# Moving the second mixture's first layer norm and router into the last steps of the retention stage, and leaving out the last tile's state update

### What does this kernel compute?

```python
h = _L0_tok_ref(...)                                   # dynamic convolution of the image
h = jnp.concatenate([h, _L0_txt_ref(...)], axis=1)     # and 32 text tokens: h is [4, 4128, 64]
h = h + _L0_attn_ref(_layernorm(h), ...)
h = h + _L0_ffn_ref(_layernorm(h), ...)                # first mixture of 8 experts
h = h + _L1_attn_ref(_layernorm(h), W_Q, W_K, W_V)     # retention
h = h + _L1_ffn_ref(_layernorm(h), ...)                # second mixture of 8 experts

def _L1_attn_ref(x, W_Q, W_K, W_V):
    ...
    Q = xpos_rope(x @ W_Q, downscale=False)
    K = xpos_rope(x @ W_K, downscale=True)
    V = x @ W_V
    ret = jnp.einsum('bnd,bmd->bnm', Q, K) * D[None, :, :]      # D: causal decay, 0.96875**(n - m)
    return jnp.einsum('bnm,bmv->bnv', ret, V)

def _L1_ffn_ref(x, Wg, bg, bias, W1, b1, W2, b2):
    x_flat = x.reshape(-1, D_MODEL)
    gate_logits = x_flat @ Wg + bg + bias
    topk_vals, topk_idx = jax.lax.top_k(gate_logits, TOP_K)     # TOP_K = 2
    topk_w = jax.nn.softmax(topk_vals, axis=-1)
    combine = (jax.nn.one_hot(topk_idx, NUM_EXPERTS, dtype=x.dtype) * topk_w[..., None]).sum(axis=1)
    h = jax.nn.relu(jnp.einsum('td,edh->teh', x_flat, W1) + b1)
    y = jnp.einsum('teh,ehd->ted', h, W2) + b2
    return jnp.einsum('ted,te->td', y, combine).reshape(x.shape)
```

### What was edited?

The mean, the centring and the variance of the mixture's group 0 are placed on VectorE in retention's step for group 9, the power on GpSimd there; in the step for group 10 VectorE makes the normed rows, TensorE turns them through a free part of retention's projection banks and makes the logits in bank 3. The top-two selection runs after the addition of tile 31, the weights after that of tile 32, and they are turned in bank 2. Group 1's norm follows behind. Tile 32 no longer makes the key-value product nor the state update.

```diff
@@ -468,12 +468,16 @@
+        def place(ph, g):
+
+            return 3 if ph == "x" and g == 0 else bank[ph]
+
         def logits(pe, ph, g, par):
 ...
                 for t in range(TG):
-                    dst = ps[:, bank[ph], 0:GT * E].rearrange("p (t h c e) -> p t c h e", t=TG, h=2, c=2)[:, t, c]
+                    dst = ps[:, place(ph, g), 0:GT * E].rearrange("p (t h c e) -> p t c h e", t=TG, h=2, c=2)[:, t, c]
                     mm = pe.matmul(dst, ztm[:, par, c, P * t:P * t + P], wrB[:, 0 if ph == "m" else 1, :], start=True, stop=True, skip_group_check=True)
@@ -481,7 +485,7 @@
             for t in range(TG):
-                mm = pe.transpose(ps[:, bank[ph], P * t:P * t + P], combS[:, B * t:B * t + B, :].rearrange("p b x -> p (b x)").bitcast(F32), ident[:, :])
+                mm = pe.transpose(ps[:, 2 if ph == "x" and g == 0 else bank[ph], P * t:P * t + P], combS[:, B * t:B * t + B, :].rearrange("p b x -> p (b x)").bitcast(F32), ident[:, :])
             mm.then_inc(S(ph + "ct_mm"), 1)
@@ -515,16 +519,6 @@
                 turn_comb(pe, "m", 0)
-
-        def first_pe(pe, ph):
-
-            pe.wait_ge(S("deep_ready"), 1)
-            pe.wait_ge(S(ph + "z_ready"), 1)
-            turn(pe, ph, 0, 0, 0)
-            turn(pe, ph, 0, 0, 1)
-            logits(pe, ph, 0, 0)
-            pe.wait_ge(S(ph + "lg_used"), 1)
-            turn_comb(pe, ph, 0)
@@ -654,7 +648,9 @@
-            first_pe(pe, "x")
+            turn_comb(pe, "x", 0)
+            pe.wait_ge(S("xlg_used"), 1)
+            pe.wait_ge(S("xcx_ready"), 1)
             pe.wait_ge(S("ret_added"), NT)
@@ -682,7 +678,7 @@
                 k = TG * g + t
-                if t == 2 and g + 1 < NG:
+                if t == 2:
                     pe.wait_ge(S("rzt_ready"), 2 * g + 3)
@@ -715,9 +711,24 @@
+            def turn_x(c):
+
+                k = TG * (NG - 1) + c + 1
+                if c == 0:
+                    pe.wait_ge(S("xz_ready"), 1)
+                pe.wait_ge(S("rope_read"), k + 1)
+                pe.wait_ge(S("val_ready"), k + 1)
+                z = zz[:, 0].rearrange("p (k n) -> p k n", n=P)
+                for t in range(TG):
+                    mm = pe.transpose(ps[:, t, 320:320 + P], z[:, TG * c + t, :], ident[:, :])
+                mm.then_inc(S("xtp_ready"), 1)
+
             def outputs(k, t):
-                pe.wait_ge(S("state_ready"), k + 1)
+                if k < NT - 1:
+                    pe.wait_ge(S("state_ready"), k + 1)
+                else:
+                    pe.wait_ge(S("ret_added"), NT - 1)
                 pe.wait_ge(S("pmat_ready"), k + 1)
@@ -738,15 +749,21 @@
                         outputs(TG * g + t - 1, (t - 1) % TG)
-                    key_values(g, t)
-                    if t < 2 and ahead is not None:
-                        turn(ahead, 1 - par, t)
+                    if t < TG - 1 or ahead is not None:
+                        key_values(g, t)
+                    if t < 2:
+                        if ahead is not None:
+                            turn(ahead, 1 - par, t)
+                        else:
+                            turn_x(t)
                     if t < TG - 1 or ahead is not None:
 ...
                         project(ahead, 1 - par, t - 1)
+                    elif t == 1:
+                        logits(pe, "x", 0, 0)
@@ -917,7 +934,7 @@
             v.wait_ge(S(ph + "lg_ready"), g + 1)
-            src = ps[:, bank[ph], 0:GT * E].rearrange("p (j e) -> p j e", e=E)
+            src = ps[:, place(ph, g), 0:GT * E].rearrange("p (j e) -> p j e", e=E)
             if ph == "x":
@@ -1075,11 +1092,6 @@
-            v.wait_ge(S("ret_added"), NT)
-            for _ in top_two(v, "x", 0):
-                pass
-            for _ in weights(v, "x", 0):
-                pass
             v.wait_ge(S("xzt_ready"), 1)
@@ -1133,31 +1145,53 @@
+            def x_stats():
+
+                moe_sum_v(v, "x", 0, 0)
+                v.wait_ge(S("xmean_ready"), 1)
+                v.tensor_tensor(four(cen[:, 0]), grp(0), bc(three(ln_mean[:, 0]), D), ALU.subtract).then_inc(S("xcen_ready"), 1)
+
+            def x_norm():
+
+                v.wait_ge(S("xrs_ready"), 1)
+                v.wait_ge(S("rtp_ready"), 2 * NG)
+                v.tensor_tensor(zz[:, 0].rearrange("p (k h d) -> p h k d", h=2, d=D), cen[:, 0].rearrange("p (h k d) -> p h k d", h=2, d=D),
+                                ln_rs[:, 0].rearrange("p (h k) -> p h k", h=2).unsqueeze(3).to_broadcast([P, 2, 2 * TG, D]), ALU.mult).then_inc(S("xz_ready"), 1)
+
             def step(g, par, ahead, far):
 ...
                         ln_norm(v, "r", ahead, 1 - par)
+                    if t == 0 and ahead is None:
+                        x_norm()
                     mask(g, t)
-                    if ahead is None and t == 0:
-                        v.wait_ge(S("ret_added"), 2 * TG)
-                        moe_sum_v(v, "x", 0, 0)
-                        moe_sum_v(v, "x", 1, 1)
-                    if ahead is None and t:
-                        moe_var_v(v, "x", t - 1, t - 1)
                     if t == 1 and far is not None:
                         ln_stats(v, "r", far, par)
+                    elif t == 1 and ahead is not None:
+                        x_stats()
                     if t == 2 and far is not None:
                         var(far, par)
-                    update(g, t)
+                    elif t == 2 and ahead is not None:
+                        moe_var_v(v, "x", 0, 0)
+                    if t < TG - 1 or ahead is not None:
+                        update(g, t)
 ...
             steps(v, step)
+            v.wait_ge(S("ret_mm"), NT - 1)
+            add(NT - 2)
+            for _ in top_two(v, "x", 0):
+                pass
             v.wait_ge(S("ret_mm"), NT)
             add(NT - 1)
+            for _ in weights(v, "x", 0):
+                pass
+            moe_sum_v(v, "x", 1, 1)
+            moe_var_v(v, "x", 1, 1)
@@ -1238,8 +1272,9 @@
                     s.wait_ge(S("xct_put"), 16 * (g - 1))
-                s.activation(cT[:, par, :], ps[0:32, bank["x"], 0:TW], ACT.Copy).then_inc(S("xct_ready"), 1)
-                s.activation(combT[:, par, :], ps[:, bank["x"], 0:TW], ACT.Copy).then_inc(S("xcx_ready"), 1)
+                b = 2 if g == 0 else bank["x"]
+                s.activation(cT[:, par, :], ps[0:32, b, 0:TW], ACT.Copy).then_inc(S("xct_ready"), 1)
+                s.activation(combT[:, par, :], ps[:, b, 0:TW], ACT.Copy).then_inc(S("xcx_ready"), 1)
@@ -1256,9 +1291,9 @@
         def first_s(s, ph):
-            evac_zx(s, 0, 0)
             tanh_s(s, ph, 0)
             evac_comb(s, ph, 0, 0)
+            ln_scalar(s, ph, 1, 1)
@@ -1329,6 +1364,11 @@
         def ret_s(s):
+            def evac_x(c):
+
+                s.wait_ge(S("xtp_ready"), c + 1)
+                s.activation(ztm[:, 0, c, :].rearrange("p (t n) -> p t n", t=TG), ps[:, 0:TG, 320:320 + P], ACT.Copy).then_inc(S(("rzt_ready", "xzt_ready")[c]), 1)
+
             def values(g, t):
@@ -1341,6 +1381,8 @@
                         evac_r(s, ahead, 1 - par, t)
+                    elif t < 2:
+                        evac_x(t)
                     if t < TG - 1 or ahead is not None:
@@ -1349,8 +1391,8 @@
                         ln_scalar(s, "r", far, par)
-                    if ahead is None and t < 2:
-                        ln_scalar(s, "x", t, t)
+                    elif t == 1 and ahead is not None:
+                        ln_scalar(s, "x", 0, 0)
@@ -1400,17 +1442,14 @@
                         ln_pool(p, "r", far, par)
-                    if ahead is None and t == 1:
-                        p.wait_ge(S("rz_ready"), NG)
-                        for n in range(2):
-                            moe_center_p(p, "x", n, n)
-            
+                    elif t == 2 and ahead is not None:
+                        ln_pool(p, "x", 0, 0)
 ...
             p.wait_ge(S("rtp_ready"), 2 * NG)
-            for n in range(2):
-                moe_norm_p(p, "x", n, n)
+            moe_center_p(p, "x", 1, 1)
+            moe_norm_p(p, "x", 1, 1)
```

### What did one profiled run look like?

How to read it: one execution, slowest core, us unless ns; L and a number is a source line. 1 busy time by engine, 2 the same in 40 slices (tenths; PEclk the granted TensorE clock), 3 DMA queues, 4 the chain that set the end, 5 groups by cost and what they waited for, 6 DMA issues and landing times. The chain is left out here.

```text
span 1146.1 us, 18059 instructions
## 1 busy us (share of the span) xinstructions
PE 991.8 (87%) x7193; PEld 591.2 (52%) x7193; DVE 742.1 (65%) x1368; ACT 439.8 (38%) x640; POOL 254.3 (22%) x174
## 2 busy tenths in 40 slices
PE   2689967599999988999998799999659999999996
PEld 0234445377777754545453477777524444444443
DVE  1799869644444557676767488887546666676652
ACT  1010035323333344454544232322126665565653
POOL 1000024134444351000001144443402212221100
PEclk9799989899999999999999899999769999999998
DMA  8876030000000000000000000010045555585554
GB/s 186 196 160 132 0 87 1 0 4 1 1 1 1 1 28 1 1 1 1 1 1 1 14 29 15 29 29 15 1 112 114 119 129 128 126 183 125 127 122 105
DMA packets 42180, 66.70 MB, mean 58 GB/s; under 512 B 30801, under 2 KB 32817, under 8 KB 40305
## 3 DMA queue, kind: packets, MB, share of 16 engines
q1 hardware_dynamic: 41600, 64.89, 25.3%
q10 hardware_dynamic: 432, 0.59, 0.2%
q0 software_dynamic: 64, 0.07, 0.0%
HBM read 60.14 MB, written 5.36 MB: 57 GB/s over the span
## 5 line engine op out<-in xcount | busy, mean ns | idle before, releaser
L417 POOL TENSOR_TENSOR ln_rs<-ln_ve,nhalf 128x12 f32<-128x12 f32 x44 | 101.4, 2304 | 326.3 <-DVE ln_ve L374 227.8
L1308 ACT ACTIVATE hc<-ps 128x768 f32<-128x768 f32 x176 | 133.0, 807 | 80.5 <-PE ps L611 80.3
L611 PE MATMUL ps<-zc,gw1x 64*64 64x384 f32 x1408 | 133.0, 493 | 9.5 <-DVE zc L1044 9.5
L1044 DVE SCALAR_TENSOR_TENSOR zc<-ztm,cS 128x768 f32<-128x768 f32 x88 | 99.3, 1143 | 47.8 <-DMA cS<-router_weights 45.1
L622 PE MATMUL ps<-hc,gw 64*64 64x384 f32 x1408 | 129.2, 482 | 0.0
L993 DVE TENSOR_TENSOR hc<-hact,ps 128x768 f32<-128x768 f32 x88 | 83.8, 952 | 55.3 <-PE ps L547 34.2
L1583 PE MATMUL ps<-ring,ident 128*128 128x512 f32 x224 | 99.1, 603 | 5.5 <-DVE ring L1679 2.5
L848 DVE TENSOR_TENSOR zs<-sig,ps 128x768 f32<-128x768 f32 x44 | 42.0, 954 | 93.8 <-PE ps L315 90.2
L1274 ACT ACTIVATE hact<-ps,fb 128x768 f32<-128x768 f32 x88 | 74.4, 897 | 53.5 <-PE ps L537 53.5
L622 PEld LDWEIGHTS ps<-hc,gw 64*64 64x64 f32 x1408 | 53.7, 133 | 59.8 <-issue 55.7
L611 PEld LDWEIGHTS ps<-zc,gw1x 64*64 64x64 f32 x1408 | 50.1, 134 | 61.5 <-issue 59.6
(11 more groups left out here) (227 smaller groups left out, 1717.8 us busy)
## 6 DMA issues: line engine op xcount, KB each, us to landing
cS<-router_weights SPq DMA_DIRECT2D x88, 384.0 KB, 8.9
rows<-in_x_rows_dram SPq DMA_DIRECT2D x24, 528.0 KB, 11.7
tabc<-in_tables_dram SPq DMA_DIRECT2D x11, 384.0 KB, 3.1
out_dram<-hid SPq DMA_DIRECT2D x8, 384.0 KB, 10.8
xch<-in_x_dram SPq DMA_DIRECT2D x2, 1024.0 KB, 10.4
lnbuf<-in_x_dram SPq DMA_DIRECT2D x2, 1024.0 KB, 21.9
wdyn<-dynamic_weights SPq DMA_DIRECT2D x8, 144.0 KB, 3.2
out_dram<-hid SPq DMA_DIRECT2D x4, 256.0 KB, 3.7
```

The lines of the kernel that those rows point to most:

```text
L417: p.tensor_tensor(ln_rs[:, par], ln_ve[:, par], nhalf[:, :], ALU.pow).then_inc(S(ph + "rs_ready"), 1)
L611: mm = pe.matmul(ps[half[f], 2 * (u % 2) + h, 0:TW], gw1x[half[h], P * e + 64 * f:P * e + 64 * f + 64], zc[half[h], k, :], start=True, sto ...
L1044: v.scalar_tensor_tensor(zc[:, k:k + 2, :], ztm[:, par, q // 4, :].unsqueeze(1).to_broadcast([P, 2, TW]), 1.0, cS[:, q // 4, e:e + 2, :], ...
L1308: s.activation(hc[:, u % 4], ps[:, b:b + 2, 0:TW], ACT.Relu).then_inc(S("xh_act"), 1)
```

### How long did it take before?

| | |
|---|---|
| time before, median of 3 | 1149.47 us |
| the profiled execution's own time | 1147.97 us |
| its span | 1146.1 us |
| busy share of the span: PE, DVE, ACT, POOL | 87%, 65%, 38%, 22% |
| mean granted TensorE clock | 0.958 |
| retention's score products of tile 32 (the last) start | 812.36 us |
| first expert product of the second mixture starts | 843.72 us |

### What was expected?

It took one serial chain after retention's last output to bound the kernel where the change acts; weights turned near 821.3 instead of 833.30, 12 us earlier, carried whole to the end, gave 1137.5 us, range 1134.5 to 1141.5.

### Faster or slower?

Run time went down by 1.2%.

The changed kernel takes 1134.78 us (median of 4 runs, 1133.92 to 1137.74) against 1149.57 us before on the same chip (4 runs): a ratio of 0.9877 with a 95% interval of 0.9856 to 0.9897. The profiled execution took 1134.38 us against 1147.97, and its span is 1132.5 us against 1146.1: 13.6 us less.

A forecast was written before the change was run, and what follows sets the result against it.

The forecast's parts named there:

- The size of the gain: Tail between retention and mixture: group 0's weights turned near 821.3 us instead of 833.30, 12 us earlier.
- price in retention: Retention's step for group 9: three VectorE passes and two small operations, 3.2 us against about 1.3 idle per tile; 1.3 us delay.
- Tile 31's addition: End of retention: the mask and tile 31's output and addition were to end near 815 us.
- Selection, one addition and the weights: Tail behind tile 31's addition: these were to take 6.2 us, up to the turned weights near 821.3.
- 4.7 us for the last interval: Retention's last tiles: tiles were taken to come 4.7 us apart, from 799.55 to 804.23.
- The scores of tile 32: Retention's last tile: scores start near 812.9 us behind 1.5 us of logits, close to 812.36 before, as a 2.1 us wait goes.
- the granted clock only as a danger: Mixture: idle stretches pull TensorE's clock down earlier, at half for longer, costing over 12 us; about 1153 us; slower 0.02.
- the logits at 1.5 us: Retention's last step: group 0's logits on TensorE were taken to last 1.5 us ahead of tile 32's scores.
- Left-out update: Retention's tile 32: the last state update is gone, so that tile's output can hide; no separate size given.
- last output under the selection: End of retention: tile 32's output hides under the top-two selection; no separate size given.
- group 1's norm under the DMA wait: Behind retention: group 1's norm, now behind, still fits under the DMA wait; no separate size given.
- The rest of the mixture was unchanged: Mixture: unchanged and TensorE-bound, so the gain should reach the end.

### Why was the prediction right?

**The main cause** is that norm and router of the mixture's first group no longer run behind retention. Before, the combine weights of that group were turned (transposed on TensorE) 833.30 - 812.36 = 20.9 us after retention's last scores began, with everything between on one chain; after the change it takes 819.99 - 811.71 = 8.3 us. These 12.7 us, nearly all of the 12.9 that the stretch from retention's first turning to the first expert product lost (200.2 to 187.3 us), are the gain. With tile 32's update put back and all else placed, the stretch was 189.1 us, so that placement alone gives 11.1 us. The left-out update alone gave 3.4 us, and 1.8 on top of the placement. Part of what the placement gives works through TensorE's granted clock, which no longer falls in the last step: useless products that held the clock up in the kernel before, with no work moved, gave 3.55 us, and 2.4 us once the last update was left out.

**Where the 12.9 us lie.** A row of kernels leads from the one before to the changed one, and neighbours differ by one part of the change, once also by the useless products: 200.2 us before; 196.8 with the last update left out (-3.4, part of it because the granted clock came back before the logits); 194.4 with the clock also held up by useless products (-2.4); 191.2 with group 0's norm in the steps for groups 9 and 10, group 1's behind retention, and no useless products (-3.2: 3.8 us of waits for squares, variance and state, less 0.7 paid where the passes went); 189.4 with turning and logits placed too (-1.8); 187.3 with the selection ahead of the last addition (-2.1). The steps depend on their order. Counted only to the turned weights, without the trip through memory that varies by half a microsecond, they are 3.4, 1.9, 3.1, 2.1 and 2.0 us.

**The size of the gain was right, its price in retention nearly.** The prediction put 12 us on the turned weights: from 833.30 to 821.3. They came at 819.99, or 820.8 counted from retention's start as before (that start was 0.8 us earlier): 12.5 us gained, and 0.3 more because the read-back took 5.32 us instead of 5.69. Tile 31's addition was forecast to end near 815 and ended at 814.37, 815.2 counted in this way; the half microsecond lies behind it. Selection, one addition and the weights were put at 6.2 us and took 819.99 - 814.28 = 5.7, because tile 32's addition (817.85) ran while ScalarE made the weights' first step (817.97), for which VectorE had to wait anyway. With the earlier start that makes the 13.6 us between the two profiled executions. The medians, 1149.6 and 1134.8 us, differ by 1.2 us more, which is within the scatter of runs (before: 1146.5 to 1152.4 us in 19 of them); so the time fell near the low end of the range, 2.7 us below the forecast 1137.5. Of these 2.7, only the 0.5 us on the turned weights are the change's own; the rest is where the executions happened to lie.

**The price in retention** was forecast as 1.3 us for three passes on VectorE and 0.5 for norm and turning. In sum that was nearly right: the turnings of tiles 30 and 31 came 5.29 and 5.61 us after the ones before them, against 4.68, so 0.6 and 0.9 us late. The first delay is that of the sum and the centring. The second has two parts: VectorE began the rotation 2.28 us after the turning of tile 30 instead of 1.98, behind the pass for the variance (0.3 us), and GpSimd's addition of the rotated parts took 1.92 us instead of 1.27 beside VectorE's product of norm and rows (0.65 us). So the three passes cost 0.9 us, less than forecast, and the norm 0.65, more, and that not for lack of idle time on VectorE. The forecast took 4.7 us for the last interval too, and rightly: it was 5.34 us before, with passes of both groups' norms in it, and fell to 4.68. Against the kernel before, the net price was therefore 0.7 us. The scores of tile 32 were forecast for 812.9 and began at 811.71, 812.5 counted as above.

**What was missing is the clock.** The prediction named the granted clock only as a danger, that it might fall earlier. It went the other way: TensorE no longer had the waits of 2.1 and 1.3 us in the last step, and the clock stayed at 1.00 until 815 us and more. The sum was right all the same because it took the logits at 1.5 us and hid the last output, without saying that this needed the full clock; at half the clock, as before, the logits take 2.75 us and each tile's output 2.8 instead of 1.5. No row was given for the 1.5 us, so this part of the agreement was not reasoned out, and it was luck as far as the text shows. Useless products in the waits of the kernel before, and nothing else, took 3.55 us off the stretch (1146.7 us against 1149.4 before, ratio 0.9969, 0.9955 to 0.9982). The Trainium skill, "TensorE: Matmul & The Clock Gate", in "What's actually happening", says that the gate has just two levels and follows how busy TensorE has been recently. The traces agree: windows show 0.50 and 1.00, and values between them where a change falls inside, and filling the waits alone kept the clock at 1.00.

**Left-out update, last output under the selection, group 1's norm under the DMA wait** came as forecast. Put back, the update cost 1.8 us; with the selection behind the last addition the stretch grew by 2.1 us (output and addition, 1.5 and 0.4 us, make 1.9). Group 1's normed rows were ready at 828.59 us, 1.5 us before the first expert product at 830.07 and well before they are turned at 832.83.

**The rest of the mixture was unchanged**, 302.4 us from its first product to the end in both, so the gain reached the end whole, as the prediction said.

### What carries over to other kernels?

When one stage ends and the next begins with a serial chain for its first group, look for the last steps of the stage that have no "group ahead" of their own: they have free slots of just the kind that the next stage's first group needs, and here the placement saved 11.1 us of tail and cost 0.7 us net in the steps that took the work up (tiles 29 to 32: 15.58 us against 14.87). Put operations in order so that work which doesn't need the last result comes before the wait for it. Read the granted clock of the tail before costing it: here a chain of short products with waits of one or two microseconds ran at half the clock, and removing the waits paid twice, by the waits themselves and by products in half the time.

### What did the runs show of the hardware?

**VectorE and GpSimd hold each other up.** The timeline of the changed kernel, and that of before, have:

```profile
802.76 0.95 DVE L1158 TENSOR_TENSOR lnbuf<-lnbuf,ln_rs 128x768 f32<-128x768 f32 x1
...
802.92 1.92 POOL L1437 TENSOR_TENSOR rot<-rA,rB 128x512 f32<-128x512 f32 x1 [0.35 <-DVE rB L1114]
...
808.24 1.27 POOL L1437 TENSOR_TENSOR rot<-rA,rB 128x512 f32<-128x512 f32 x1 [3.40 <-DVE rB L1114]
```

```profile
812.84 0.17 DVE L437 TENSOR_SCALAR ln_ve<-ln_var 128x12 f32<-128x12 f32 x1
...
815.51 1.47 POOL L452 TENSOR_TENSOR lnbuf<-lnbuf,ln_rs 128x768 f32<-128x768 f32 x1
...
815.94 1.07 DVE L437 TENSOR_SCALAR ln_ve<-ln_var 128x12 f32<-128x12 f32 x1
```

The same addition on GpSimd takes 1.92 us when it starts 0.16 us into VectorE's product (which has 0.79 us to go), and 1.27 without it. It is so throughout retention: of the changed kernel's 33 additions ten took 1.92 us and the others 1.26 to 1.28; before it was nine (1.91 or 1.92), and the one that had no such product beside it there, at 802.90 us, took 1.27. In the other direction the same tiny operation on VectorE takes 1.07 us instead of 0.17 and ends with GpSimd's product. The Trainium skill, "SBUF — State Buffer", in "Who interferes with whom", says that the two share a port pair under an exclusive lock. By it an operation of VectorE with two SBUF inputs contends with one of GpSimd that reads SBUF, and one with a single input only in VectorE's two-port modes. The traces agree with the first: VectorE's product has two inputs, and GpSimd's addition, which came later, lost 0.65 us. The tiny operation has a single input and lost 0.90 us, so by that rule it would have to be in a two-port mode, which no view here shows. The contention gave 0.65 us of the 1.5 us delay in retention.

**The granted clock also fell in unchanged code, in some executions only.** The windows of before and of the kernel with the update put back, at the start of the first mixture, where both run the same code and TensorE had been about as busy in the window ahead (2.59 and 2.76 of 5 us):

```profile
420.00:425.00 5.00, 5.00 (x35) 3.05 (x33) 3.19 (x7) 3.02 (x4) 3.52 (x3) 1.00 0.00 0
```

```profile
420.00:425.00 5.00, 3.73 (x15) 2.07 (x15) 1.91 (x2) 2.63 (x6) 4.84 (x4) 0.68 0.04 15
```

The four kernels whose profiled execution has this fall (0.66 to 0.73 from 420 to 425 us) came into retention at 645.8 to 647.6 us, the four without it at 642.8 to 644.1. Of the 3.0 us between the two kernels shown, 1.65 were there before the fall (the turning behind the same 2.24 us wait starts at 419.62 and 421.27), and 1.5 came with it: eight products that take 1.45 us before take 2.77 there, and the next logits start at 422.03 and 425.18. What made the clock fall there, and whether it is chance in each execution or belongs to a kernel, stays open, with one profile of each.
